# Moving the second half's normalization, keys, queries and values among attention's first row products, in an eight-core transformer block

## The chip, the cores and the metric

One Trainium2 chip, all 8 cores, one launch. Two cores share one of the four batch elements. Each core computes everything that precedes attention for the whole sequence of its batch element (1024 positions, 128 channels), and then attention and the last layer for its own half of the positions (512, in blocks of 128 that alternate between the two cores). No core talks to another. The metric is the device time of the slowest core in microseconds (us), as the median of several runs.

The engines are named as in the profile: PE (TensorE, matrix products), DVE (VectorE), ACT (ScalarE), POOL (GpSimd) and SP (SyncE, which here only issues DMAs). The array for products reads SBUF and writes PSUM, which has 8 banks of 512 float32 per partition. The engines run their own instruction streams in order and wait for each other by semaphores.

## What is computed

Four residual blocks follow each other: a time mix (RWKV) with its channel mix, an expert layer, causal self-attention, the same expert layer again. The part that the change touches is the attention:

```python
def _L0_attn_b_ref(x, Wq, bq, Wk, bk, Wv, bv, Wo, bo, gamma, beta, rel_bias):
    H, D = (16, 8)
    xn = (x - mu) * jax.lax.rsqrt(var + 1e-05) * gamma + beta
    q = (xn @ Wq.T + bq).reshape(Bx, Nx, H, D).transpose(0, 2, 1, 3)
    k = (xn @ Wk.T + bk).reshape(Bx, Nx, H, D).transpose(0, 2, 1, 3)
    v = (xn @ Wv.T + bv).reshape(Bx, Nx, H, D).transpose(0, 2, 1, 3)
    attn = jnp.einsum('bhnd,bhmd->bhnm', q, k) * scale
    attn = attn + rel[None]
    attn = jnp.where(mask, -jnp.inf, attn)
    attn = jax.nn.softmax(attn, axis=-1)
    out = jnp.einsum('bhnm,bhmd->bhnd', attn, v)
    out = out.transpose(0, 2, 1, 3).reshape(Bx, Nx, C)
    return out @ Wo.T + bo

x = x + _L0_attn_b_ref(_layernorm(x, axis=-1), ...)
x = x + _L0_ffn_ref(_layernorm(x, axis=-1), ...)
```

## The kernel before

**Stages.** Up to about 139 us the core runs the time mix, the channel mix and the first expert layer (`f1`) on tiles of 256 or 512 positions, in orders written out by hand for each engine. Then comes attention, and from about 240 us the last normalization and the second expert layer.

**Halves.** Attention works on two halves of the sequence, 512 positions each. For a half, `ln4` (class `Norm`) normalizes: PE centres (`pe_centre`: four float32 products of 256 columns, which the profile shows as 8 records of L261), ACT squares (L272), PE takes the mean of the squares (`pe_var`, L276, 2 records), ACT makes the factors by a logarithm and an exponential (L286, L293), DVE multiplies (`dve`, L303), ACT applies gamma and beta (L310) and writes `H`. From `H` PE makes keys (L1158), queries (L1178) and values (L1201). Keys and queries are each split into three bfloat16 parts: ACT rounds the first part (L1162; L1184 and L1185), DVE makes the other two (L1168 to L1173; L1190 to L1194). DMAs then lay the parts out by head in `KK`, `QL` and `QU`: SP sends the keys (`sp_keys`, 6 DMAs a half, L1229) and the query rows for `QU` (`sp_upper_queries`, 6 DMAs, L1240), POOL the second half's query rows for `QL` (`pool_queries`, 6 DMAs, L1240).

The first half's normalization, keys and queries are woven into the last steps of `f1`. The second half's centring and variance follow `f1` on PE, ahead of `pe_attention`; ACT's and DVE's parts of it follow there too.

**Events.** `pe_attention`, `dve_attention` and `act_attention` walk one list of events, `numbered`, and each takes from it what is its own. `pe_attention` begins with waits for the loads of the first half's keys and queries, of the relative bias rows and of the masks (`at_k_ld`, `at_q0_ld`, `at_q_ld`, `at_q2_ld`, `at_rel_ld`, `at_key_rows`).

- A *row product* (`piece`, L1288) multiplies queries by keys for one bank of 512 columns, only so that DVE can read the bank and take the maximum of every row (L1362, with the causal mask; L1365 without). There are 80 of them: 6 for each group of 4 heads in the first half (four of one 512-column product, two of two 256-column ones), 14 in the second.
- `part` and `max` make the negative maxima of a group, turn them on PE (L1294), copy them (L1382); SP sends them into the query rows (`sp_maxima`, L1261).
- `scores` are the products for a unit of two banks with the maxima included (L1314, the mask L1318), which ACT takes to the exponential (L1437); `pv` multiplies by the values (L1331).

Row products, maxima, keys, queries, the bias and the outputs share a ring of three PSUM banks (0, 4, 5): each waits until DVE has freed what stood there three ring items before. Values use bank 1; the second half's centring and variance use banks 6 and 7.

The table `entry` says ahead of which row product the second half's work is put into the list; the function `make_pieces` reads it:

```python
entry = {0: [("norm", 1)], 2: [("keys", 1)], 4: [("queries", 1)], 6: [("values", 0)], 9: [("values", 1)],
         13: [("bias", 0)]}
...
while made[0] < min(upto, len(pieces)):
    n = made[0]
    events.extend((kind, 0, arg) for kind, arg in entry.get(n, ()))
    events.append(("piece", *pieces[n]))
```

Here `norm` is DVE's multiplication alone. The first unit of scores comes behind row product 14 (counted from 0).

Of the kernel before, what the change touches and what calls it, by code (L numbers as in the profile page):

```python
# [97 lines left out]
def build(nc, x, w, out):  # L98
    with ExitStack() as ctx:
# [906 lines left out]
        def cut_work(n, dt=F32):  # L1006
# [33 lines left out]
        pieces = [(u, i) for u, (half, _) in enumerate(GROUPS) for i in range(len(ITEMS[half]))]  # L1040
        last_piece = [max(n for n, (v, _) in enumerate(pieces) if v == u) for u in range(len(GROUPS))]
        last_unit = [max(n for n, (v, _, _) in enumerate(UNITS) if v == u) for u in range(len(GROUPS))]
        entry = {0: [("norm", 1)], 2: [("keys", 1)], 4: [("queries", 1)], 6: [("values", 0)], 9: [("values", 1)],
                 13: [("bias", 0)]}
        events, made, late_maxima = [], [0], []

        def make_pieces(upto):
# [171 lines left out]
        def sp_keys(e, h):  # L1219
            if h == 0:  # L1220
                e.wait_ge(A["key_rows"], 16 * 3)
            for p in range(3):
                if p == 0:
                    e.wait_ge(A["k_hi"], h + 1)
                else:
                    e.wait_ge(A["k_split"], 3 * h + p + 1)
                for r in [r for r in range(TERMS) if K_PARTS[r] == p]:
                    dst = KK[r:QK_ROWS:TERMS].rearrange("p a b n -> p (a b) n")[:, :, h * CH:(h + 1) * CH]
                    e.dma_start(dst, K3[h][p]).then_inc(A["k_ld"], 16)  # L1229

        def lower_queries(h):
            return QL[:, :, :, h * HQ:(h + 1) * HQ]
# [17 lines left out]
        def sp_queries(e):  # L1250
            query_rows(e, 0, 1, lower_queries(0), A["q2_ld"])
# [5 lines left out]
        def sp_maxima(e, u):  # L1257
            half, g = GROUPS[u]
            e.wait_ge(A["mxt"], u + 1)
            for dst in (lower_queries(half)[MAX0:ROWS, g], QU[MAX0:ROWS, g])[:1 + half]:  # L1260
                e.dma_start(dst, MXT[u % 2][0:NMAX, :]).then_inc(nm_ld[u], 16)  # L1261
# [4 lines left out]
        def pe_attention(e):  # L1266
# [9 lines left out]
            for kind, u, arg, no in numbered:  # L1276
# [14 lines left out]
                elif kind == "max":  # L1291
                    e.wait_ge(A["n3"], u + 1)
                    for i in range(HS):
                        m = e.transpose(bk.bitcast(BF16)[0:NMAX, i * P:(i + 1) * P], N3[u % 2][:, i, :], at_col["ident16"])  # L1294
                    m.then_inc(A["ready"], 1)
                elif kind == "keys":
                    pe_keys(e, arg, bk, A["ready"])
                elif kind == "queries":
# [173 lines left out]
        @block.sync  # L1472
        def _(e):
            e.dma_start(tile(X, 0), tile(x, 0)).then_inc(s_x[0], 16)
            load_packed(e, "first")
            for c in range(1, NT):
                e.dma_start(tile(X, c), tile(x, c)).then_inc(s_x[c], 16)
            load_packed(e, "tm")
            load_packed(e, "f")
            load_packed(e, "cm")  # L1480
            load_packed(e, "rel")
            e.dma_start(w1_raw, w["W1"]).then_inc(s_w, 16)
            e.dma_start(w2_raw, w["W2"]).then_inc(s_w, 16)
            for g in ("bits", "at"):
                load_packed(e, g)
            sp_attention_early(e)
            sp_keys(e, 0)
            sp_queries(e)
            sp_keys(e, 1)
            sp_maxima(e, 0)  # L1490
            sp_upper_queries(e)
            for u in range(1, len(GROUPS)):
                sp_maxima(e, u)
            e.wait_ge(f2.added, f2.q0 + 1)
            e.dma_start(out, XO).then_inc(stored, 16)
            e.wait_ge(stored, 16)
# [63 lines left out]
        @block.tensor  # L1560
        def _(e):
            e.wait_ge(s_c["first"], 16)
            for stage, c in woven(
                    (ln1.pe_centre, 3.80, 6.30, 8.10, 12.22), (ln1.pe_var, 4.80, 7.30, 11.70, 23.60),
                    (tm.pe_kvr, 8.62, 13.10, 18.35, 29.67), (pe_rel, 16.18, 17.32, 21.43, 22.56),
                    (tm.pe_out, 25.41, 34.16, 37.62, 46.63), (ln2.pe_centre, 27.73, 36.74, 42.62, 54.85),
                    (ln2.pe_var, 29.16, 38.17, 47.15, 56.49), (cm.pe_r, 32.76, 41.59, 50.70, 59.47),
                    (cm.pe_hidden, 34.68, 43.86, 52.27, 61.80), (cm.pe_out, 39.37, 48.64, 57.41, 70.00),
                    (ln3.pe_centre, 43.34, 51.75, 64.26, 73.97), (ln3.pe_var, 45.92, 54.33, 66.58, 76.00),
                    (f1.pe_logits, 55.37, 57.01, 73.57, 79.19),  # L1570
                    (f1.pe_z, 60.51, 65.02, 67.10, 68.49, 72.06, 82.49, 83.88, 85.57), (f1.pe_turn, 63.86, 85.17),
                    (f1.pe_spread, 64.80, 66.36, 69.78, 73.35, 75.78, 82.27, 86.86),
                    (f1.pe_y, 74.49, 76.51, 77.90, 79.59, 80.98)):
                stage(e, c)
            f1.pe(e, {9: [(ln4.pe_centre, 0)], 11: [(ln4.pe_var, 0)], 14: [(pe_keys, 0)], 15: [(pe_queries, 0)]}, F1_LOOP)
            ln4.pe_centre(e, 1)
            ln4.pe_var(e, 1)
            pe_attention(e)
            ln5.pe(e)
            for c in range(NOWN // TC):  # L1580
                f2.pe_logits(e, c)
            f2.pe(e)
# [148 lines left out]
```

## Time and profile before

| | before |
|---|---|
| median of 3 runs | 279.53 us (279.02 to 280.94) |
| profiled execution | 279.41 us |
| its span, slowest core (6) | 277.6 us |
| spans of the 8 cores | 274.0 to 277.6 us |
| mean granted clock, core 6 | 0.931 |
| PE, DVE, ACT busy | 84%, 70%, 59% of the span |
| first row product, core 6 | 148.26 us |
| first score product, core 6 | 163.71 us |

The span runs from the first to the last instruction of the core. Busy shares are means over stages with different limits. In the timelines a row has its start, its busy time, the engine, the line of the code, the operation, the tile written and those read, the shape, how many instructions are merged, and in brackets how long the engine was idle ahead of it and what ended that. Records of matrix products overlap a little, as their ends are modelled; the chain of waits shows the time by which each moves the work on.

### The profile page before, as it was taken

How to read it: one execution, taken by the hardware profiler on the slowest of the kernel's cores; microseconds unless marked ns; L12 is line 12 of the kernel's file. 1: busy time of each engine (PE TensorE's matmuls, PEld its weight loads, DVE VectorE, ACT ScalarE, POOL GpSimd, SP SyncE). 2: the span in 40 equal slices, each digit the busy share in tenths (PEclk: the TensorE clock that was granted, in tenths of full speed). 3: DMA queues.
4: the chain of work that ended last, by engine and by line, in shares of the span. 5: the costliest groups of instructions: out<-in, count | busy, mean ns of one | idle time of the engine just before them, and what ended most of it. 6: DMA issues, size and time to landing. Idle time of an engine off the chain costs nothing.

```text
span 277.6 us, 4047 instructions; the slowest of 8 cores (274.0 to 277.6 us)
## 1 busy us (share of the span) xinstructions
PE 231.8 (84%) x1373; PEld 150.6 (54%) x1373; DVE 195.0 (70%) x454; ACT 163.1 (59%) x266; POOL 72.3 (26%) x76
## 2 busy tenths in 40 slices
PE   4698396677799999899945979999898899779995
PEld 2474164455667877677621535555354555456772
DVE  0479997855578989877933889898878600166875
ACT  3576874556679748667722224555465678247871
POOL 1016684924422139960010530000000000020042
PEclk9999577979999999999996689999999999779999
DMA  5970000000000059211150630000000000000001
GB/s 103 321 242 0 2 0 2 0 0 0 0 0 2 1 123 200 64 55 56 37 151 14 150 72 11 1 2 2 4 0 4 1 5 2 1 0 0 2 0 38
DMA packets 8793, 11.57 MB, mean 42 GB/s; under 512 B 916, under 2 KB 6836, under 8 KB 8516
## 3 DMA queue, kind: packets, MB, share of 16 engines
q1 hardware_dynamic: 8028, 10.65, 14.5%
q0 software_dynamic: 336, 0.46, 0.9%
q8 instruction: 11, 0.18, 0.3%
q10 hardware_dynamic: 408, 0.20, 0.3%
q14 instruction: 10, 0.08, 0.1%
HBM read 6.77 MB, written 0.26 MB: 25 GB/s over the span
## 4 chain that ended last, share of the span: by engine, by line
PE 49%; DVE 25%; issue 10%; ACT 6%; DMA 5%; POOL 2%; SPq 1%; DVEq 0%; ACTq 0%
PE pair L1331 7%; PE pair L1314 5%; DVE work L1362 4%; PE pair L1288 4%; PE pair L785 4%; PE pair L786 3%; PE pair L787 3%; PE pair L878 3%; PE pair L870 3%; PE pair L871 3%; DVE gated_lo L845 2%; PE pair L559 2%; DMA c_tm<-in_tm 2%; DMA QL<-c_tm 2%; PE pair L796 2%
## 5 line engine op out<-in xcount | busy, mean ns | idle before, releaser
L1437 ACT ACTIVATE under_gated<-pair 128x1024 f32<-128x1024 f32 x40 | 40.3, 1023 | 33.2 <-PE pair L1314 33.0
L1362 DVE CUSTOM_DVE_ANT_0 work<-pair,c_at 128x512 bf16<-128x512 f32 (+1 forms) x64 | 32.4, 553 | 7.9 <-PE pair L1288 7.4
L818 DVE TENSOR_TENSOR work<-work,pair 128x1024 f32<-128x1024 f32 (+1 forms) x25 | 29.4, 1178 | 10.8 <-PE pair L796 7.3
L807 ACT ACTIVATE work<-pair,c_f 128x512 f32<-128x512 f32 x48 | 30.1, 681 | 7.0 <-PE pair L787 6.8
L827 ACT ACTIVATE gated_hi<-work 128x1024 fp32r<-128x1024 f32 (+1 forms) x25 | 25.4, 1025 | 9.0 <-DVE work L818 6.3
L845 DVE TENSOR_TENSOR gated_lo<-work,gated_hi 128x1024 fp32r<-128x1024 f32 (+1 forms) x23 | 30.2, 1318 | 0.6 <-ACT gated_hi L827 0.4
L1288 PE MATMUL pair<-KK,QL 110*128 110x512 bf16 (+1 forms) x64 | 22.3, 397 | 6.7 <-DMA QL<-c_tm 4.4
L1314 PE MATMUL pair<-QL,KK 112*128 112x256 bf16 (+1 forms) x128 | 23.1, 267 | 0.4 <-DMA QU<-work 0.4
L870 PE MATMUL pair<-gated_hi,w_hi 128*128 128x512 f32 x48 | 23.0, 478 | 0.0
L668 POOL TENSOR_TENSOR h_lo<-X,h_hi 128x256 fp32r<-128x256 f32 x2 | 1.4, 724 | 82.1 <-ACT h_hi L664 82.1
L1331 PE MATMUL pair<-under_gated,VS 128*32 128x256 f32 (+1 forms) x384 | 22.3, 350 | 0.1
L785 PE MATMUL pair<-h_hi,w_hi 128*128 128x512 f32 x48 | 21.0, 437 | 0.9 <-issue 0.8
L1365 DVE TENSOR_REDUCE work<-pair 128x1 f32<-128x512 f32 x32 | 20.5, 684 | 1.1 <-PE pair L1288 0.7
L786 PE MATMUL pair<-h_lo,w_hi 128*128 128x512 f32 x48 | 19.5, 406 | 0.0
L787 PE MATMUL pair<-h_hi,w_lo 128*128 128x512 f32 x48 | 19.5, 405 | 0.0
L871 PE MATMUL pair<-gated_hi,w_lo 128*128 128x512 f32 x48 | 18.9, 394 | 0.0
L878 PE MATMUL pair<-gated_lo,w_hi 128*128 128x512 f32 x48 | 15.5, 405 | 0.2
L1288 PEld LDWEIGHTS pair<-KK,QL 110*128 110x128 bf16 x64 | 5.9, 104 | 16.2 <-DVE work L1362 8.4
L1314 PEld LDWEIGHTS pair<-QL,KK 112*128 112x128 bf16 x128 | 11.7, 100 | 5.5 <-ACT under_gated L1437 1.1
L400 PE MATMUL pair<-H,KK 128*128 128x256 f32 x48 | 13.5, 439 | 0.6 <-DVE work L459 0.6
L1331 PEld LDWEIGHTS pair<-under_gated,VS 128*32 128x32 f32 x384 | 9.7, 109 | 7.6 <-issue 3.6
L1318 PE MATMUL pair<-c_bits 128*128 128x128 bf16 x64 | 13.5, 224 | 0.0
(209 smaller groups left out, 487.3 us busy)
## 6 DMA issues: line engine op xcount, KB each, us to landing
QL<-in_W SPq DMA_DIRECT2D x2, 1024.0 KB, 11.2
KK<-in_key_rows SPq DMA_DIRECT2D x1, 2048.0 KB
KK<-under_h SPq DMA_DIRECT2D x12, 128.0 KB
QL<-REL SPq DMA_DIRECT2D x12, 80.0 KB
c_at<-in_at SPq DMA_DIRECT2D x1, 641.0 KB, 13.0
c_cm<-in_cm SPq DMA_DIRECT2D x1, 640.0 KB, 8.2
X<-in_x SPq DMA_DIRECT2D x4, 128.0 KB, 3.6
QU<-REL SPq DMA_DIRECT2D x12, 40.0 KB
```

The source lines that it names most:

```text
L785: e.matmul(ps[:, k, :], w1_hi[:, ex, ks], h_hi[:, at], start=True, stop=False)
L786: e.matmul(ps[:, k, :], w1_hi[:, ex, ks], h_lo[:, at], start=False, stop=False)
L787: m = e.matmul(ps[:, k, :], w1_lo[:, ex, ks], h_hi[:, at], start=False, stop=True)
L807: ins = e.activation(R[s % 2][:, k, :], self.z_ps[s % 2][:, k, :], ACT.Relu, bias=at_col["b1"][:, ex * HB + k:ex * HB + k + 1])
L818: e.tensor_tensor(HGT[s % 2][:, ks, :], R[s % 2][:, ks, :], self.g_ps.unsqueeze(1).to_broadcast([P, ks.stop - ks.start, CH]), ALU.mult).th ...
L845: e.tensor_tensor(HG_LO[:, s % NHG, ks, :], HGT[s % 2][:, ks, :], HG_HI[:, s % NHG, ks, :].bitcast(F32), ALU.subtract).then_inc(made, 1)
L870: e.matmul(yb, w2_hi[:, ex, k, :], HG_HI[:, s % NHG, k, :], start=False, stop=False)
L1288: m = e.matmul(bk[:, c0:c0 + n], query_columns(half, g, j, k0 >= CH, slot * P, P)[0:MAX0], KK[0:MAX0, g, j, k0:k0 + n], start=True, stop=T ...
L1314: m = e.matmul(ps[:, c0:c0 + n], KK[0:ROWS, g, j, kb * P:(kb + 1) * P], query_columns(half, g, j, kb >= 4, q0, n)[0:ROWS], start=True, sto ...
L1331: m = e.matmul(PVB[32 * j:32 * j + 32, q0:q0 + n], VS[:, g, v0:v0 + 32], PR[unit_no[u, arg, i] % NPR][:, b, c0:c0 + n], start=(kb == 0), s ...
L1362: ins = e.tensor_tensor_reduce(dump[no % 2][i][:, 0:n], bk[:, c0:c0 + n], at_col["mask"][:, CH - n:], 1.0, 1e8 * NEG, ALU.add, ALU.max, dst)
L1437: e.activation(PR[n % NPR], s_ps[n % 2][:, :, :], ACT.Exp).then_inc(A["exps"], 1)
```

## The change

The table `entry` is rewritten, so that the second half's work stands behind more row products; centring and variance become events of this list (`centre`, `variance`) and are no longer called ahead of `pe_attention`; `sp_maxima(0)` stands ahead of `sp_keys(1)` on SP. ACT's own code is unchanged, its order follows the list. No instruction is added or removed.

```diff
--- before.py
+++ after.py
@@ -1040,8 +1040,8 @@
         pieces = [(u, i) for u, (half, _) in enumerate(GROUPS) for i in range(len(ITEMS[half]))]
         last_piece = [max(n for n, (v, _) in enumerate(pieces) if v == u) for u in range(len(GROUPS))]
         last_unit = [max(n for n, (v, _, _) in enumerate(UNITS) if v == u) for u in range(len(GROUPS))]
-        entry = {0: [("norm", 1)], 2: [("keys", 1)], 4: [("queries", 1)], 6: [("values", 0)], 9: [("values", 1)],
-                 13: [("bias", 0)]}
+        entry = {0: [("centre", 1)], 2: [("variance", 1)], 6: [("norm", 1)], 8: [("values", 0)], 10: [("keys", 1)],
+                 12: [("queries", 1)], 13: [("values", 1)], 16: [("bias", 0)]}
         events, made, late_maxima = [], [0], []
 
         def make_pieces(upto):
@@ -1293,6 +1293,10 @@
                     for i in range(HS):
                         m = e.transpose(bk.bitcast(BF16)[0:NMAX, i * P:(i + 1) * P], N3[u % 2][:, i, :], at_col["ident16"])
                     m.then_inc(A["ready"], 1)
+                elif kind == "centre":
+                    ln4.pe_centre(e, arg)
+                elif kind == "variance":
+                    ln4.pe_var(e, arg)
                 elif kind == "keys":
                     pe_keys(e, arg, bk, A["ready"])
                 elif kind == "queries":
@@ -1486,8 +1490,8 @@
             sp_attention_early(e)
             sp_keys(e, 0)
             sp_queries(e)
+            sp_maxima(e, 0)
             sp_keys(e, 1)
-            sp_maxima(e, 0)
             sp_upper_queries(e)
             for u in range(1, len(GROUPS)):
                 sp_maxima(e, u)
@@ -1573,8 +1577,6 @@
                     (f1.pe_y, 74.49, 76.51, 77.90, 79.59, 80.98)):
                 stage(e, c)
             f1.pe(e, {9: [(ln4.pe_centre, 0)], 11: [(ln4.pe_var, 0)], 14: [(pe_keys, 0)], 15: [(pe_queries, 0)]}, F1_LOOP)
-            ln4.pe_centre(e, 1)
-            ln4.pe_var(e, 1)
             pe_attention(e)
             ln5.pe(e)
             for c in range(NOWN // TC):
```

On PE, where `f1` ends and attention begins, the order before, with the semaphores that each row waits for (L261 centring, L276 variance, L1288 row product, L1158 keys):

```order
L261 MATMUL pair<-X,c_at 128x2x128 [waits f1_added,c_at_loaded]
L261 MATMUL pair<-X,c_at 128x2x128 x3
L276 MATMUL pair<-RS,c_first 128x512 [waits ln1_squared]
L1288 MATMUL pair<-KK,QL 128x512 [waits at_q2_ld,at_q_ld,f1_gated,at_q0_ld,at_k_split,at_k_ld,at_q_f32,at_rel_ld,at_key_rows]
L1288 MATMUL pair<-KK,QL 128x512
L1158 MATMUL pair<-H,c_at 128x512 [waits ln1_affined]
```

and with the change:

```order
L261 MATMUL pair<-X,c_at 128x2x128 [waits f1_gated,at_q2_ld,at_k_split,at_q_ld,at_q_f32,at_q0_ld,c_at_loaded,at_k_ld,f1_added,at_rel_ld,at_key_rows]
L261 MATMUL pair<-X,c_at 128x2x128 x3
L1288 MATMUL pair<-KK,QL 128x512 x2
L276 MATMUL pair<-RS,c_first 128x512 [waits ln1_squared]
L1288 MATMUL pair<-KK,QL 128x512
L1288 MATMUL pair<-KK,QL 128x512 [waits at_free]
```

The waits for the loads have moved from the first row product to centring, and two row products stand ahead of the variance.

On DVE at the same place, before (L303 the multiplication of the normalization, L1362 reads of row products, L1168 to L1173 the split of the second half's keys):

```order
L1194 TENSOR_TENSOR c_tm<-XP,c_tm 128x256
L303 TENSOR_TENSOR LNL<-pair,RS 128x512
L1362 ISA work<-pair,c_at 128x512
L1362 ISA work 128x1
L1362 ISA work<-pair,c_at 128x512
L1362 ISA work 128x1
L1168 SCALAR_TENSOR_TENSOR XP<-pair,c_first,under_h 128x512
```

and with the change, where all reads of row products have the line L1366, the last two reads of row product 5 and the first of row product 6, then the rows around the keys:

```order
L1366 ISA work<-pair,c_at 128x256
L1366 ISA work 128x1
L303 TENSOR_TENSOR LNL<-pair,RS 128x512
L1366 ISA work<-pair,c_at 128x512
L1366 ISA work 128x1
...
L1386 COPY work<-pair 8x256
L1168 SCALAR_TENSOR_TENSOR XP<-pair,c_first,under_h 128x512
L1171 CAST under_h<-XP 128x512
```

The multiplication has moved behind six row products, and the keys' split behind ten and behind the copy of the first maxima (L1386, before L1382).

On SP (L1229 the second half's keys, L1261 maxima, L1240 query rows), as a piece of the difference:

```order
 L1240 DMA QL<-c_tm 8x16x256 x2
+L1261 DMA QL<-work 2x4x256
 L1229 DMA KK<-under_h 8x16x512 x6
-L1261 DMA QL<-work 2x4x256
 L1240 DMA QU<-c_cm 8x16x256 x6
```

The first maxima now leave ahead of the keys, and the query rows still follow behind both.

## Rows read from the trace of the kernel before

**Rows 1.** The page's first line, and its shares of the chain of waits by engine.

```profile
span 277.6 us, 4047 instructions; the slowest of 8 cores (274.0 to 277.6 us)
...
PE 49%; DVE 25%; issue 10%; ACT 6%; DMA 5%; POOL 2%; SPq 1%; DVEq 0%; ACTq 0%
```

**Rows 2.** Timeline of PE, core 6: start, busy us, line, shape, idle before and its releaser.

```profile
140.13 1.97 PE L261 MATMUL pair<-X,c_at 128*128 128x256 f32 x8 [1.29 <-DVE X L885]
142.78 1.12 PE L276 MATMUL pair<-RS,c_first 128*128 128x512 f32 x2 [0.69 <-ACT RS L272]
148.26 1.01 PE L1288 MATMUL pair<-KK,QL 110*128 110x512 bf16 x2 [4.35 <-DMA QL<-c_tm]
...
153.13 1.22 PE L1178 MATMUL pair<-H,c_at 128*128 128x256 f32 x2 [1.30 <-DVEq L1373]
...
163.71 0.27 PE L1314 MATMUL pair<-QL,KK 112*128 112x256 bf16 x1
...
169.60 0.28 PE L1314 MATMUL pair<-QL,KK 112*128 112x256 bf16 x1
```

**Rows 3.** Chain of waits: start, us by which the work moved on, engine, tile, line.

```profile
119.76 1.73 PE pair L261 x8
...
127.48 0.86 PE pair L276 x2
...
149.27 1.71 PE pair L1158 x2
```

**Rows 4.** Timeline of DVE, core 6, from the normalization to the first maxima's copy.

```profile
145.32 0.69 DVE L303 TENSOR_TENSOR LNL<-pair,RS 128x512 f32<-128x512 f32 x1 [4.22 <-ACT RS L293]
148.88 0.69 DVE L1362 CUSTOM_DVE_ANT_0 work<-pair,c_at 128x512 bf16<-128x512 f32 x1 [2.87 <-PE pair L1288]
...
151.80 0.75 DVE L1168 SCALAR_TENSOR_TENSOR XP<-pair,c_first,under_h 128x512 f32<-128x512 f32 x1 [1.61 <-PE pair L1288]
...
155.34 0.42 DVE L1190 TENSOR_TENSOR XP<-XP,c_cm 128x256 f32<-128x256 f32 x1 [0.38 <-ACT XP L1185]
...
156.47 0.42 DVE L1362 CUSTOM_DVE_ANT_0 work<-pair,c_at 128x256 bf16<-128x256 f32 x1
...
157.84 0.69 DVE L1362 CUSTOM_DVE_ANT_0 work<-pair,c_at 128x512 bf16<-128x512 f32 x1
...
159.59 0.69 DVE L1362 CUSTOM_DVE_ANT_0 work<-pair,c_at 128x512 bf16<-128x512 f32 x1 [0.26 <-DVE work L1418]
...
160.82 0.28 DVE L1382 COPY work<-pair 8x256 bf16<-8x256 bf16 x1
```

**Rows 5.** Stretches, core 6: us, busy PE, PEld, DVE, ACT, POOL; clock, DMA share, GB/s.

```profile
148.00:149.00 1.00, 0.74 (x2) 0.47 (x3) 0.12 (x1) 0.00 (x0) 0.00 (x0) 0.50 0.00 0
157.00:158.00 1.00, 0.93 (x5) 0.19 (x4) 1.00 (x7) 0.57 (x4) 1.00 (x3) 0.75 0.77 178
158.00:159.00 1.00, 1.00 (x7) 0.81 (x8) 1.00 (x4) 0.21 (x2) 1.00 (x2) 1.00 1.01 175
160.00:161.00 1.00, 0.43 (x3) 0.16 (x4) 1.00 (x5) 0.30 (x2) 0.92 (x2) 1.00 0.48 71
```

**Rows 6.** Timeline of ACT, core 6: the square of the second half's normalization.

```profile
142.13 0.60 ACT L272 ACTIVATE RS<-pair 128x512 f32<-128x512 f32 x1 [3.73 <-PE pair L261]
```

**Rows 7.** DMA issues of the stretch 150 to 172, core 6: KB each, us to landing.

```profile
KK<-under_h SPq DMA_DIRECT2D x6, 128.0 KB
QL<-c_cm POOLq DMA_DIRECT2D x6, 64.0 KB, 4.0
QU<-c_cm SPq DMA_DIRECT2D x6, 64.0 KB
```

**Rows 8.** Timeline of SP's DMA issues, core 6.

```profile
151.73 3.89 SPq L1229 DMA_DIRECT2D KK<-under_h  x6
...
161.85 3.90 SPq L1240 DMA_DIRECT2D QU<-c_cm  x6
166.13 21.61 SPq L1261 DMA_DIRECT2D QL<-work  x4
```

## The prediction

> **What bounds the kernel now.** I read the cores and the span first, then the chain of waits, then the timelines of TensorE (PE), VectorE (DVE) and ScalarE (ACT) around the place of the edit. The profiled execution took 279.41 us, of which the span is 277.6 [rows 1]; 1.8 us lie around it, and I take them as unchanged. The median of the runs shown is 279.53, so the profiled execution stands 0.1 below it, and the sum can be read against either.
>
> The chain has PE for half of the span and DVE for a quarter [rows 1], but the edit touches only the stretch from 139 to about 164 us, between the first expert layer and the first score product. Three things are to be seen there.
>
> First, PE has nothing to do. Its row at 148.26 is the first row product of attention, and it ended an idle time of 4.35 us that a load of the first half's queries ended [rows 2]. Inside the longer gap ahead of it stand the two rows that the change moves: centring of the second half at 140.13 and its variance at 142.78 [rows 2]. Had they not been there, PE would have been idle from 138.84 (140.13 less its 1.29 of idle) to 148.26, which is 9.4 us. The rest of that normalization lay in the gap too: DVE multiplied at 145.32 [rows 4], three microseconds before the first row product. So before the change this work costs nothing; its cover is the wait for the load.
>
> Second, from 148.88 on DVE sets the pace. It reads one bank after another; between its first read and the first score product at 163.71 its long idles are 1.61 (for the second half's key product and its first rounding) and 0.38 (for the queries) [rows 2, 4].
>
> Third, PE's granted clock is 0.50 in the slice from 148 to 149, which is the 1.2 GHz level, and it comes back to 2.4 GHz inside the slice 157 to 158, after PE had worked without a break since 153.13 [rows 2, 5]. The same shape of two 512-column float32 products takes 0.86 at the upper level and 1.71 at the lower one [rows 3].
>
> **The change part by part.** Row products are counted from 0, in the order in which DVE reads them.
>
> *Centring (4 products, 8 records).* In the changed order its row carries every wait that the first row product carried, the query loads among them, and stands ahead of it. It can no more run in the gap. At the upper level the same eight records took 1.73 [rows 3]; at the lower, by the ratio above, 3.46. PE will have been idle for 9.4 us instead of 4.35, and after 4.35 the clock was already down, so I take the lower level. The first row product starts at 148.26 + 3.46 = 151.72, DVE's first read at 148.88 + 3.46 = 152.34. Cost **+3.46**. The other end is 1.73.
>
> The Trainium skill, "TensorE: Matmul & The Clock Gate", section "Part 1: The HAM clock gate", says the same of the cause: the throttled state is the default and activity releases it. By that rule alone the centring pays for the restart, which agrees with the 0.50 here; what it would give further on is a rival below.
>
> *Variance (1 product, 2 records).* It stands between row products 1 and 2 and waits for ACT's square. Before, centring began at 140.13 and at 1.73 ended at 141.86; the square began at 142.13 and the variance at 142.78 [rows 2, 3, 6], so 0.27 and 0.65 later. After: square at 151.99, ready at 152.64. Row products 0 and 1 hold PE for 1.01 [rows 2], to 152.73, so the variance waits for nothing and runs 152.73 to 154.44 at the lower level (1.71). Row product 2 follows, and DVE reads it 0.62 after its start (148.88 less 148.26), at 155.06. DVE had done its first two at 152.34 + 1.31 (148.88 to 151.80 less 1.61) = 153.65. It stands idle for **+1.41**; at the upper level the variance ends 0.85 sooner and the idle is 0.56.
>
> *Normalization on DVE.* One multiplication of 0.69 [rows 4] leaves the free gap and enters DVE's busy stretch: **+0.69**. Its factors are no new wait: they came 1.68 after the variance's end (142.78 + 0.86 to 145.32), so at 156.12, and DVE is in row products 2 to 5 until 155.06 + 1.31 + 1.37 (156.47 to 157.84 for the pair of short banks [rows 4]) = 157.74.
>
> *Keys behind row product 9 and the first maxima.* Product, ACT's rounding and DVE's start lay 2.53 apart (149.27 to 151.80) at the lower clock, 1.68 at the upper (0.85 less). The product now waits for the bank of row product 8, which DVE frees at its end (159.59 + 0.69 in the old times); until the maxima's copy ends (160.82 + 0.28) DVE has 0.82 of other work. The wait becomes 0.86 or 1.71 where it was 1.61: **-0.75**, or +0.10.
>
> *Queries behind row product 11.* 2.21 from product to DVE (153.13 to 155.34) at the lower clock, 1.59 at the upper; row products 10 and 11 cover 1.37 of it. The wait is 0.22 or 0.84 where it was 0.38: **-0.16**, or +0.46.
>
> *Values, bias and SP.* The values run on PE between reads that DVE is still doing, and ACT has no exponential before the first scores; the bias only changes place. All of it lies under DVE's reads, and costs at most a row product's delay, 0.4, if that cover is gone. SP sends the first maxima before the keys: they wait for nothing behind them any more, but the first score product stands behind row product 14 in both orders, so an earlier landing releases nothing. SP's queue behind them holds six key loads and six query loads, and POOL's six query loads and then its copy of the own rows. All move back by the slip; the second half's first row product comes nine row products and three units of scores later and moves back as far.
>
> **Sum.** 3.46 + 1.41 + 0.69 - 0.75 - 0.16 = 4.65. For keys and queries I take the upper clock, since centring, two row products and the variance then make a stretch of unbroken work as the one before 157 was. With both at the lower it is 6.12 (a fall is possible: PE is busy 0.43 of the slice 160 to 161 when it only feeds DVE [rows 5]); with the variance at the upper too, 3.80. Behind the first scores every wait is for something made in this stretch, so I let the whole slip go to the end: 279.41 + 4.65 = **284.1**.
>
> **Rivals.**
>
> *The clock never falls, or centring is cheap.* Centring at 1.73 and the variance at the upper level: 3.80 - 1.73 = 2.1, so 281.5, within 1% of before. It decides if PE runs centring at clock 1.00 at 148. Against it: the 0.50 in that slice after a shorter idle.
>
> *The clock comes back early.* By the page named above, unbroken activity lifts the throttle, and centring with what follows it is such a batch. As a mechanism of this kernel: the variance and all behind it at the upper level, 3.80, 283.2. The rows bear it out in part, since the clock did come back after unbroken work; I count it into the forecast's range.
>
> *The weave pays.* What it takes off the path are the two waits of DVE, 1.61 and 0.38, against 0.69 for the multiplication: 279.41 - 1.30 = 278.1. It needs centring and variance to cost nothing, so PE would have to run them before the query loads land. It decides at PE's row of centring: before 148 or after. The order speaks against it, since the loads' waits stand on that row. If the slip were partly made up behind the scores, the time would lie between this and the forecast.
>
> *The second maxima come late.* Six key loads of 128 KB and twelve query loads of 64 KB [rows 7], 1.5 MB, went out from 151.73 to 165.75, the key loads and the last six query loads ten microseconds apart [rows 8]; now the key loads start when the keys are rounded, near 162, and both batches of query loads follow at once. At 175 KB per us [rows 5] they need 8.8 us, to about 172. The second maxima's 4 KB were sent at 166.13 and used by 169.60 [rows 2, 8], at most 3.47 later; now they are sent near 170.8, while the others still move, and are due at 174.2. If they leave only at 172 they come 1.3 late: 285.4. The Trainium skill, "Trainium Kernel Development and Optimization", section "Key Constraints", says that the queues of SP, ACT and POOL share the same 16 engines and interleave; the share of 1.01 in the slice 158 to 159, with SP's and POOL's loads out, agrees.
>
> **How the numbers follow.** Slower by the sum with its clock variants (283.2 to 285.5): 0.66. Late second maxima or keys and queries at the lower clock on top (285.4 to 286.4): 0.19. Cheap centring or a slip partly made up (279 to 282.3): 0.12. The weave pays: 0.03. About 1%, 2.8 us, is what a measurement of this kernel can tell from no change. So slower 0.84, same 0.13, faster 0.03. The range is 281.5 (cheap centring) to 286.4 (6.12 with 0.9 of the late maxima).
>
> **What would show it.** Right: PE has no row between 138.9 and 148; centring starts near 148.3 with 3.4 us at clock 0.50; DVE's first read near 152.3; an idle of about 1.4 before row product 2; the first score product near 167.5 to 168. Wrong: centring before 147, a first read near 149 or 150.5, or a first score late by 4 and an end that is not.

## The result, and the profile after

The changed kernel takes 287.76 us (median of 4 runs, 286.58 to 287.80) where the kernel before took 279.48 in the same comparison: a ratio of 1.0277, interval 1.0231 to 1.0323. It is slower, as predicted, but by 8.3 us and not by 4.6, and the time lies above the predicted range. Here and below a median is of all runs of a kernel, while ratios and their intervals leave out the few slow ones, in which the cores of a die ran at a lower granted clock.

The profiled execution took 286.58 us. The page's first line, the shares of its chain of waits and one row of its costliest groups (busy us, mean ns | idle ahead and what ended it):

```profile
span 284.7 us, 4048 instructions; the slowest of 8 cores (279.9 to 284.7 us)
...
PE 49%; DVE 22%; issue 10%; DMA 7%; ACT 6%; POOL 3%; SPq 1%; DVEq 0%; ACTq 0%; POOLq 0%
...
L1318 PE MATMUL pair<-QL,KK 112*128 112x256 bf16 (+1 forms) x128 | 22.6, 263 | 2.9 <-DMA QL<-work 2.4
```

Against [rows 1] DMA has gone from 5% to 7% of the chain and DVE from 25% to 22%. The last row names what is new: the score products (L1318 now, L1314 before) wait for a DMA of the maxima into `QL`. In what follows the end of `f1` is the start of its last row on DVE (L885): 140.41 on the slowest core, 0, and 139.30 on core 6 before. Timeline of PE on core 0:

```profile
149.69 3.75 PE L261 MATMUL pair<-X,c_at 128*128 128x256 f32 x8 [9.72 <-DMA QL<-c_tm]
153.24 1.04 PE L1288 MATMUL pair<-KK,QL 110*128 110x512 bf16 x2
154.13 1.12 PE L276 MATMUL pair<-RS,c_first 128*128 128x512 f32 x2
...
168.30 0.27 PE L1318 MATMUL pair<-QL,KK 112*128 112x256 bf16 x1
...
174.35 0.27 PE L1294 MATMUL pair<-c_bits,work 128*8 128x128 bf16 x2 [0.52 <-DVEq L1425]
177.04 0.28 PE L1318 MATMUL pair<-QL,KK 112*128 112x256 bf16 x1 [2.42 <-DMA QL<-work]
...
178.19 1.93 PE L1335 MATMUL pair<-under_gated,VS 128*32 128x256 f32 x16
```

The free gap is empty now (9.72 idle), and centring runs behind it, as foreseen in the prediction. The second group's first score product stands at 177.04, behind an idle of 2.42 for its maxima; the same product before, at 169.60, waited for nothing [rows 2]. DVE in the same stretch (L1366 is the read of a row product):

```profile
153.91 0.69 DVE L1366 CUSTOM_DVE_ANT_0 work<-pair,c_at 128x512 bf16<-128x512 f32 x1 [11.69 <-PE pair L1288]
...
155.51 0.69 DVE L1366 CUSTOM_DVE_ANT_0 work<-pair,c_at 128x512 bf16<-128x512 f32 x1 [0.29 <-PE pair L1288]
...
158.12 0.69 DVE L303 TENSOR_TENSOR LNL<-pair,RS 128x512 f32<-128x512 f32 x1
...
163.13 0.75 DVE L1168 SCALAR_TENSOR_TENSOR XP<-pair,c_first,under_h 128x512 f32<-128x512 f32 x1 [1.20 <-ACT under_h L1162]
...
166.67 0.42 DVE L1190 TENSOR_TENSOR XP<-XP,c_cm 128x256 f32<-128x256 f32 x1 [0.22 <-ACT XP L1185]
```

SP's DMA issues on that core, DVE's copy of the second maxima, and the chain of waits where it passes through them:

```profile
161.96 0.68 SPq L1261 DMA_DIRECT2D QL<-work  x1
163.06 3.93 SPq L1229 DMA_DIRECT2D KK<-under_h  x6
167.03 3.89 SPq L1240 DMA_DIRECT2D QU<-c_cm  x6
```

```profile
170.73 0.27 DVE L1386 COPY work<-pair 8x256 bf16<-8x256 bf16 x1
```

```profile
171.03 5.96 DMA QL<-work
176.99 0.05 issue
177.04 0.28 PE pair L1318
```

The second half's keys leave SP at 163.06, 22.7 us behind the end of `f1`; before it was 12.4 (151.73 [rows 8] less 139.30). The upper queries follow at once, where there were ten microseconds from one to the other. The 4 KB of the second maxima are copied by 171.00 and sent at 171.03, so SP's issuing does not hold them up; but they need 5.96 us to arrive. The stretches of core 0 (us, busy time of PE, PEld, DVE, ACT, POOL; granted clock, DMA share, GB/s):

```profile
149.00:150.00 1.00, 0.31 (x1) 0.34 (x2) 0.00 (x0) 0.00 (x0) 0.00 (x0) 0.50 0.00 0
154.00:155.00 1.00, 1.00 (x3) 0.40 (x3) 1.00 (x3) 0.08 (x1) 0.00 (x0) 0.94 0.00 0
...
165.00:167.00 2.00, 1.87 (x7) 1.10 (x6) 1.78 (x10) 0.84 (x2) 0.13 (x1) 0.50 0.52 161
169.00:171.00 2.00, 1.16 (x9) 0.74 (x10) 1.75 (x8) 0.85 (x1) 1.96 (x4) 1.00 0.76 140
171.00:173.00 2.00, 2.00 (x19) 1.39 (x18) 1.85 (x11) 0.87 (x2) 1.92 (x3) 1.00 0.72 134
173.00:175.00 2.00, 1.10 (x10) 0.54 (x8) 1.75 (x7) 1.35 (x2) 0.71 (x2) 1.00 0.58 121
175.00:177.00 2.00, 0.00 (x0) 0.00 (x0) 0.90 (x5) 0.00 (x0) 0.00 (x0) 1.00 0.16 33
177.00:178.00 1.00, 0.96 (x10) 0.85 (x10) 0.25 (x1) 0.00 (x0) 0.00 (x0) 1.00 0.01 4
178.00:179.00 1.00, 1.00 (x11) 0.40 (x12) 1.00 (x7) 0.70 (x1) 0.00 (x0) 0.51 0.00 0
179.00:180.00 1.00, 1.00 (x12) 0.19 (x4) 0.21 (x2) 0.32 (x1) 0.00 (x0) 0.50 0.06 16
```

and one stretch of core 6 before:

```profile
167.00:168.00 1.00, 1.00 (x6) 0.59 (x5) 1.00 (x7) 0.07 (x1) 0.00 (x0) 0.63 0.02 4
```

Two things are to be seen. From 165 to 175 the loads keep the DMA engines half to three quarters busy, where before next to nothing was left of them after 167. And after the wait the clock falls to 0.50, so the 16 products of L1335 at 178.19 take 1.93, and not the 1.07 that they take below where the clock stays up.

So the loss has two places. The timelines of all 8 cores measure both: the *first part* from the end of `f1` to the first score product, the *second part* from there to the first row product that uses the second half's upper queries. Behind that everything is as before (60.7 us to the last normalization in both kernels). Medians over the 8 cores, with the lowest and highest:

| kernel | first part, us | second part, us | wait for second maxima |
|---|---|---|---|
| before | 24.64 (24.09 to 24.93) | 15.03 (14.99 to 15.29) | none |
| after | 27.91 (26.43 to 28.44) | 18.28 (15.96 to 19.25) | 1.52 to 2.57 |

That is +3.27 and +3.25, 6.5 together. The slowest cores of the two profiled executions stand 7.1 us apart (284.7 less 277.6), as the spread has grown: the second part now differs by over 3 us between cores, the spans by 4.8 (3.6 before), and the metric takes the slowest core. The remaining 1.2 of the 8.3 lie between the profiled execution, which was the fastest of its kernel (286.58), and the median (287.76).

### The profile page after: what moved, and what is told of

Read it like the earlier page. It is cut to its first block, busy times and chain, and to the rows that moved or that the text cites. A ratio compares the mean times of both kernels' runs of the same rounds, so it can differ in the third digit from the quotient of the medians.

```text
span 284.7 us, 4048 instructions; the slowest of 8 cores (279.9 to 284.7 us)
## 1 busy us (share of the span) xinstructions
PE 231.2 (81%) x1373; PEld 151.7 (53%) x1373; DVE 195.4 (69%) x454; ACT 163.1 (57%) x266; POOL 72.5 (25%) x76
## 4 chain that ended last, share of the span: by engine, by line
PE 49%; DVE 22%; issue 10%; DMA 7%; ACT 6%; POOL 3%; SPq 1%; DVEq 0%; ACTq 0%; POOLq 0%
PE pair L1335 7%; PE pair L1318 5%; PE pair L785 4%; PE pair L1288 3%; PE pair L787 3%; PE pair L786 3%; PE pair L878 3%; DVE work L1366 3%; PE pair L870 2%; PE pair L871 2%; DVE gated_lo L845 2%; DMA c_tm<-in_tm 2%; DMA QL<-c_tm 2%; DMA QL<-work 2%; PE pair L559 2%
## 5 line engine op out<-in xcount | busy, mean ns | idle before, releaser
L1366 DVE CUSTOM_DVE_ANT_0 work<-pair,c_at 128x512 bf16<-128x512 f32 (+1 forms) x64 | 32.5, 553 | 18.1 <-PE pair L1288 17.4
L1318 PE MATMUL pair<-QL,KK 112*128 112x256 bf16 (+1 forms) x128 | 22.6, 263 | 2.9 <-DMA QL<-work 2.4
L1335 PE MATMUL pair<-under_gated,VS 128*32 128x256 f32 (+1 forms) x384 | 23.2, 360 | 0.1
L1288 PE MATMUL pair<-KK,QL 110*128 110x512 bf16 (+1 forms) x64 | 20.9, 374 | 2.2 <-DVE work L1366 2.0
L400 PE MATMUL pair<-H,KK 128*128 128x256 f32 x48 | 15.9, 499 | 0.6 <-DVE work L459 0.6
L1318 PEld LDWEIGHTS pair<-QL,KK 112*128 112x128 bf16 x128 | 11.5, 99 | 7.8 <-DMA QL<-work 2.6
L400 PEld LDWEIGHTS pair<-H,KK 128*128 128x128 f32 x48 | 12.4, 262 | 4.4 <-issue 1.8
L1335 PEld LDWEIGHTS pair<-under_gated,VS 128*32 128x32 f32 x384 | 9.9, 111 | 7.9 <-issue 4.1
L261 PE MATMUL pair<-X,c_at 128*128 128x256 f32 x16 | 5.6, 515 | 9.7 <-DMA QL<-c_tm 9.7
```

The costliest lines, as they stand in the source:

```text
L400: last = e.matmul(ps, self.WM[:, m, half, :], src, start=(half == 0), stop=(half == 1), skip_group_check=True)
L1288: m = e.matmul(bk[:, c0:c0 + n], query_columns(half, g, j, k0 >= CH, slot * P, P)[0:MAX0], KK[0:MAX0, g, j, k0:k0 + n], start=True, stop=T ...
L1318: m = e.matmul(ps[:, c0:c0 + n], KK[0:ROWS, g, j, kb * P:(kb + 1) * P], query_columns(half, g, j, kb >= 4, q0, n)[0:ROWS], start=True, sto ...
L1335: m = e.matmul(PVB[32 * j:32 * j + 32, q0:q0 + n], VS[:, g, v0:v0 + 32], PR[unit_no[u, arg, i] % NPR][:, b, c0:c0 + n], start=(kb == 0), s ...
L1366: ins = e.tensor_tensor_reduce(dump[no % 2][i][:, 0:n], bk[:, c0:c0 + n], at_col["mask"][:, CH - n:], 1.0, 1e8 * NEG, ALU.add, ALU.max, dst)
```

## The experiments

The first four put back one cost, the other, and both. The ratios are to the kernel before, whose median was 280.06 to 280.20 in these comparisons.

**Centring and variance back in the gap (gap).** The changed kernel, with these two as before:

```diff
-        entry = {0: [("centre", 1)], 2: [("variance", 1)], 6: [("norm", 1)], 8: [("values", 0)], ...
+        entry = {6: [("norm", 1)], 8: [("values", 0)], ...
...
+            ln4.pe_centre(e, 1)
+            ln4.pe_var(e, 1)
             pe_attention(e)
```

> The changed kernel, with centring and variance of the second half back ahead of attention's waits; multiplication, keys, queries, values and SP's order stay as changed. Theory A (two costs that add: work taken out of a free gap, and second-half loads that now collide with the second maxima): DVE's first read 0.6 us after PE's start instead of 4.2, the first score some 4 us sooner than in the changed kernel, but the wait of the second group's scores for its maxima stays at 1.5 to 2.6; 283 to 284.5 us. Theory B (the gap and the restart at the lower clock are all of it): 280 to 281 us and no wait for the maxima.

284.09 us, 1.0136 [1.0101, 1.0172]: 3.9 us of the loss are gone. The first part is 23.38, which is 1.26 *shorter* than before, and near the 1.30 of the prediction's rival "The weave pays". But the two waits of DVE which that rival takes off are not both gone. On core 6:

```profile
157.80 0.75 DVE L1168 SCALAR_TENSOR_TENSOR XP<-pair,c_first,under_h 128x512 f32<-128x512 f32 x1 [1.20 <-ACT under_h L1162]
```

DVE waits 1.20 to 1.65 for the keys on the eight cores, where it was 1.61 [rows 4], and only the wait for the queries (0 to 0.38 before) is at most 0.05. On five cores the first score also comes with two fewer reads of row products ahead of it on DVE (16 instead of 18), and those reads then stand behind it. The second part stays at 18.67, with waits of 1.84 to 2.56.

**One line of SP's order in the kernel before (spswap).**

```diff
+            sp_maxima(e, 0)
             sp_keys(e, 1)
-            sp_maxima(e, 0)
             sp_upper_queries(e)
```

> The kernel before with one edit: SP sends the first maxima ahead of the second half's keys. Nothing of the compute moves; the key loads leave at 161.8 instead of 151.7, directly ahead of the upper queries, and the second maxima behind both near 170. If a second half's load that leaves late makes the second maxima late by itself: a wait of 2 us or more at the second group's scores, which before has none, and 282 to 284 us. If only the first stretch matters: 279.5 us.

284.72 us, 1.0159 [1.0116, 1.0203]: 4.5 us from this line alone. The first part is that of before (24.51), the second 18.23. SP on its core 0, then the PE row of the second group's scores (L1314 here) and the clock behind it:

```profile
162.15 0.68 SPq L1261 DMA_DIRECT2D QL<-work  x1
162.88 3.91 SPq L1229 DMA_DIRECT2D KK<-under_h  x6
```

```profile
173.68 0.28 PE L1314 MATMUL pair<-QL,KK 112*128 112x256 bf16 x1 [2.87 <-DMA QL<-work]
```

```profile
175.00:176.00 1.00, 1.00 (x11) 0.41 (x13) 0.92 (x6) 0.58 (x1) 0.00 (x0) 0.50 0.00 0
```

The keys, computed as early as in the kernel before, stand in SP's queue behind the first maxima and leave 23.1 us behind the end of `f1` (139.76 on this core), as late as in the changed kernel, where they are also computed late. What follows is the same: a wait (2.06 to 2.87 on the eight cores), then the granted clock at 0.50.

**The second maxima ahead of the upper queries (max1first).** The changed kernel, with

```diff
+            sp_maxima(e, 1)
             sp_upper_queries(e)
-            for u in range(1, len(GROUPS)):
+            for u in range(2, len(GROUPS)):
```

> The changed kernel; SP sends the second maxima ahead of the six upper-query loads instead of behind them. If the engines are full with the second half's loads when the maxima leave: with 0.4 MB less ahead of them the wait of the second group's scores falls from 1.5 to 2.6 us to below 1; the upper queries leave some 4 us later, and a wait of 0 to 2 us may show at the first row product of the second half, which reads their semaphore; 284.5 to 286.5 us. If the volume ahead of them is not the cause: the wait stays, 288 us or more.

283.00 us, 1.0098 [1.0073, 1.0124], better than expected: 5.0 us of the loss are gone. The first part keeps its 27.86, the second is 15.44, and no core waits. SP on core 0, then PE:

```profile
169.07 0.68 SPq L1261 DMA_DIRECT2D QL<-work  x1
169.79 3.90 SPq L1240 DMA_DIRECT2D QU<-c_cm  x6
```

```profile
172.58 0.28 PE L1318 MATMUL pair<-QL,KK 112*128 112x256 bf16 x1
...
174.40 1.07 PE L1335 MATMUL pair<-under_gated,VS 128*32 128x256 f32 x16
```

The same 4 KB, sent ahead of the six loads, are used 3.51 us later without a wait, and L1335 runs in 1.07.

**Both undone (gapmax1).** The edits of gap and of max1first together.

> Centring and variance back in the gap, and the second maxima ahead of the upper queries on SP; the later places of multiplication, keys, queries and values stay. If the two costs are all: first score 23 to 23.9 us behind the first expert layer's end (24.6 before), wait for the second maxima below 1 us, 279 to 281 us; where the upper queries are not late, 278.5.

280.51 us, 1.001 [0.9985, 1.0035]: no loss is left that can be told. The first part is 23.44, the second 15.75. The two costs explain the result; by the metric they overlap, since undone one at a time they give back 3.9 and 5.0, and together 7.5 by the ratios. No core waits any more, and of the 1.2 by which the first part is shorter than before the second takes back 0.7; the remaining half microsecond is too little for this measurement to tell.

**How much of each cost is the clock (held, heldwait).** Both add idle products to the changed kernel, into banks that are written again before anybody reads them: 9 float32 products in the gap (held), 10 bfloat16 products ahead of the second group's first score (heldwait).

```diff
+            e.wait_ge(f1.gated, f1.steps)
+            for _ in range(9):
+                e.matmul(bank[7], at_col["ident"], at_col["mask"], ...)
             pe_attention(e)
```

```diff
+                    if b == 0 and u == 1 and no_unit == first_unit[u]:
+                        e.wait_ge(A["vs"], 2)
+                        for _ in range(10):
+                            e.matmul(PVB, at_col["ident16"], REL3[0][:, 0, :], ...)
```

> The changed kernel with 9 idle float32 products on PE in the gap ahead of attention (they write a bank that nobody reads before it is written again). Theory A: the clock stays at 1.00, centring takes 1.7 us instead of 3.5, DVE's first read comes 2.0 to 2.4 us after PE's start, the wait for the second maxima stays; 285 to 286 us. Theory B (the clock is all of it): 280 to 281 us. If the clock cost nothing: 287.8 us.

> The changed kernel with ten idle bfloat16 products of 512 columns (2.2 us at the upper clock) on PE ahead of the second group's first score product, where it waits for the maxima. If the fall of the clock behind the wait costs by itself: clock 1.00 behind it, the first product with the values takes 1.0 us and not 1.9, the time from first score to the first row product with the upper queries falls by about 1 us where the wait is 2 us or more; 286.5 to 287 us. If it costs nothing: 287.8 or more.

held takes 285.50 us, 1.0211 [1.0187, 1.0234]: 1.8 us less by the ratios. PE on its core 2, where the clock was 1.00 at 148:

```profile
138.55 7.89 PE L1582 MATMUL pair<-c_at,c_cm 128*128 128x512 f32 x18
148.22 1.97 PE L261 MATMUL pair<-X,c_at 128*128 128x256 f32 x8 [1.78 <-DMA QL<-c_tm]
```

Centring takes 1.97 there instead of 3.75. From centring's start to DVE's first read it takes 2.22 on this core, 4.2 on every core of the changed kernel whose starting row is recorded, and 0.62 from the first row product to that read before [rows 2, 4]. So of the 3.6 that were added about 2.0 are the clock and 1.6 the products themselves. On cores 0 and 4 of held the time from centring's start to the read is still 3.75 and 3.56, behind an idle of 2.15 and 2.06 where the other six cores had 1.32 to 1.83: the idle work did not keep the clock up everywhere.

heldwait takes 285.22 us, 1.0184 [1.0155, 1.0212]: 2.6 less, more than the 1 that was expected. The second part is 16.96 instead of 18.28, though the maxima come as late as ever. Core 6:

```profile
172.08 2.11 PE L1314 MATMUL pair<-REL,c_bits 128*128 128x512 bf16 x9 [0.16 <-ACT under_gated L1445]
174.56 0.28 PE L1322 MATMUL pair<-QL,KK 112*128 112x256 bf16 x1 [0.37 <-DMA QL<-work]
...
175.66 1.07 PE L1339 MATMUL pair<-under_gated,VS 128*32 128x256 f32 x16
```

The idle work fills the wait, and the products behind it run at the upper clock. So of the 3.25 in the second part about 1.3 is the clock behind the wait, and about 2 the wait. Why the metric gains twice as much as the median core was not tested.

**Is it SP's queue or the engines behind it? (actmax, gapact).** The second maxima are sent from ACT's queue, behind the first exponential, in the changed kernel (actmax) and with centring back in the gap (gapact):

```diff
+                    if n == 0:
+                        sp_maxima(e, 1)
...
-            for u in range(1, len(GROUPS)):
+            for u in range(2, len(GROUPS)):
```

> The changed kernel; only the second maxima (4 KB) are sent from ACT's queue, behind its first exponential, instead of SP's, where six query loads stand ahead of them. If they are late because they stand in SP's queue behind those loads: the wait of the second group's scores (1.5 to 2.6 us) falls below 0.5, no fall of the clock behind it, the time from the first score to the first row product with the upper queries goes from 16 to 19 us back to 15 to 15.5; 283.5 to 284.5 us. If the engines that all queues share are simply full: the wait stays above 1 us, 286 to 288 us.

> Both costs undone together: centring and variance back in the gap, second maxima from ACT's queue; the later places of multiplication, keys, queries and values stay. If the two costs are all and add: first score 23 to 23.9 us behind the first expert layer's end as in the kernel with the gap filled (24.6 before), then 15 to 15.5 to the first row product with the upper queries; 278.5 to 279.5 us, at or below the kernel before. If a third cost is left: 281 us or more.

actmax takes 287.79 us, 1.027 [1.0228, 1.0313], the same as the changed kernel, and waits of 0.73 to 2.48 remain. On core 3, ACT and then PE:

```profile
170.75 0.69 ACTq L1261 DMA_DIRECT2D QL<-work  x1
```

```profile
176.30 0.28 PE L1318 MATMUL pair<-QL,KK 112*128 112x256 bf16 x1 [1.97 <-DMA QL<-work]
```

No load stands ahead of it on ACT's queue, and still it takes 5.55 us from issue to use. Its packets in the trace show that the data itself waits, and not only the signal of its arrival: the 8 packets of 512 bytes on ACT's queue run from 175.30 to 175.60, while the last of SP's loads run out (175.68). In max1first the same 8 packets start 1.37 us behind their issue at 169.07, with POOL's query loads in flight. So the place in SP's queue is not what delays it; SP's loads in flight are, from another queue too. At what stage they hold it up the trace does not say. The Trainium skill, "Trainium Kernel Development and Optimization", section "Key Constraints", says that the queues of SP, ACT and POOL feed the same 16 engines and interleave; this run agrees as far as another queue gained nothing, but an even turn for a 4 KB transfer it does not show.

gapact missed its expectation: 281.24 us, 1.0063 [1.0032, 1.0095], 2 us better than gap by the ratios, but its waits (1.81 to 2.70) and its second part (18.45) are those of gap. The two profiled executions, from which these are read, stand only 0.16 us apart (282.42 and 282.58), so they cannot show where the 2 us of the other runs come from; that is open.

**Keys and queries earlier, centring still behind the loads (early).** The changed kernel with

```diff
+        entry = {0: [("centre", 1)], 2: [("variance", 1)], 4: [("norm", 1)], 5: [("keys", 1)], 7: [("queries", 1)],
+                 8: [("values", 0)], 10: [("values", 1)], 13: [("bias", 0)]}
...
+            sp_keys(e, 1)
             sp_maxima(e, 0)
-            sp_keys(e, 1)
```

> The changed kernel with centring and variance still behind the loads' waits, but the multiplication behind 4 row products, keys behind 5, queries behind 7, values behind 8 and 10, bias behind 13, and SP's keys ahead of the first maxima as before. Theory A: first read still 4.2 us after PE's start, no wait for the second maxima, 283 to 284.5 us. Theory B: as slow as the changed kernel, 287 to 288 us, since the gap is as empty.

287.56 us, 1.0275 [1.0233, 1.0317]: as slow, for another reason. The second part is 14.61 without the late second maxima, which was right; the first grows to 30.94. PE and DVE on core 7:

```profile
157.70 1.10 PE L1158 MATMUL pair<-H,c_at 128*128 128x512 f32 x2 [2.51 <-ACT H L310]
```

```profile
159.62 0.75 DVE L1168 SCALAR_TENSOR_TENSOR XP<-pair,c_first,under_h 128x512 f32<-128x512 f32 x1 [2.23 <-PE pair L1288]
```

The key product comes so close behind the multiplication that it waits 2.51 for ACT's gamma and beta. The first scores also wait on most cores, by 0.2 to 1.0, for the first maxima, which now stand behind the keys on SP. No theory had these two, and they are not all of the 3 us: on core 7 DVE also waits 1.06 at 167.87 for a row product, behind six microseconds at clock 0.50 (161 to 167).

**More work into the gap instead of less (ahead, keysfront, keyfront).** All three start from the kernel before and move the second half's products *into* the free gap: key and query product, with the load waits behind them (ahead, in the ring; keysfront, in banks 7 and 6), or the key product alone (keyfront). The core of keyfront:

```diff
-        entry = {0: [("norm", 1)], 2: [("keys", 1)], 4: [("queries", 1)], ...
+        entry = {0: [("norm", 1)], 2: [("keys", 1), ("queries", 1)], 4: [("qsplit", 1)], ...
...
+            pe_keys(e, 1, bank[7], A["k_mm"])
             pe_attention(e)
```

Here `keys` is ACT's and DVE's part alone, `queries` PE's and ACT's in bank 6, and `qsplit` DVE's.

> The opposite of the change: the kernel before, with the second half's key and query products ahead of the first row product and PE's waits for the first half's loads moved behind them, to the first row product (the second half's key loads count on a semaphore of their own). Theory A (work in the gap is free): DVE's waits of 1.61 and 0.38 us vanish, its first read comes near 152 but nothing stalls it afterwards; 277.5 to 278.5 us. Rival (DVE's pace takes it back): 279 to 280 us.

> A version that uses the gap instead of emptying it: the kernel before, with the second half's key and query products on PE right behind the variance, ahead of the loads' waits, in the two banks that centring and variance have left; DVE splits keys behind row product 1 and queries behind 3 as before. ACT has rounded both before DVE wants them. DVE's waits of 1.61 and 0.38 go, and PE's 1.30 with them: 277.5 to 278.5 us. If PE's half clock or DVE's pace takes it back: 279.5 to 280.

> As the version with both products in the gap, but the gap takes the key product alone; the query product stands behind row product 1, in the bank that centring has left, and DVE splits the queries behind row product 3. The first row product is then held up by at most one key product. DVE's first read 9.6 to 10.2 us behind the first expert layer's end, its wait of 1.61 for the keys gone, first score 23.2 to 23.8 us behind it (24.6 before); 278.3 to 279.2 us. If it is held up as much as with both: 279.5 us.

ahead takes 279.89 us, 0.9992 [0.9973, 1.0011], keysfront 279.53, 0.9976 [0.9952, 1.0001]: no gain that can be told, as the rivals of the two had it. DVE's first read comes 13.55 and 11.01 behind the end of `f1` instead of 9.59, since two products at the lower clock overrun the gap, so what the later waits give is paid at the start; the first part is 24.58 and 24.26. keyfront takes 278.91 us, 0.995 [0.9927, 0.9974], as expected: half a percent faster than the kernel before, and the interval just leaves out no change. Its profiled execution was its fastest (277.43). On its core 2, PE and DVE:

```profile
146.29 2.07 PE L1158 MATMUL pair<-H,c_at 128*128 128x512 f32 x2 [3.01 <-ACT H L310]
148.16 1.06 PE L1288 MATMUL pair<-KK,QL 110*128 110x512 bf16 x2
149.01 1.06 PE L1178 MATMUL pair<-H,c_at 128*128 128x256 f32 x2
```

```profile
150.06 0.75 DVE L1168 SCALAR_TENSOR_TENSOR XP<-pair,c_first,under_h 128x512 f32<-128x512 f32 x1
```

The key split stands behind DVE's second read without the idle of 1.61 [rows 4], the first read is 10.16 behind `f1`, and the first part is 23.07: 1.57 less than before.

## Why the prediction was right in sign and wrong in size

**The gap and the centring: right.** On core 0 PE has no row between 139.97 and 149.69, and centring runs at 0.50. On core 6, which the sum was made for, the first read moved from 148.88 [rows 4] to 152.49: +3.61 where the prediction had +3.46. held shows that the clock and the products share this about equally.

**The variance: too high.** The prediction took the lower clock for it and an idle of 1.41. On core 0 the slice from 154 to 155 has 0.94, so the clock came back about where centring and two row products end, and DVE waited 0.29, on core 6 too. The variant with the upper clock (0.56) was nearer.

**Multiplication, keys, queries: right within half a microsecond, one of them by luck.** 0.69 with no idle ahead; 1.20 for the keys (0.86 predicted, 1.61 before); 0.22 for the queries, as predicted, but not in the way predicted. The query product ran at the lower clock (1.22 on PE, at 164.47 on core 0), and DVE's split began 2.20 behind its start and not 1.59; it only came to the same wait because the product started while DVE still had 0.5 of the keys' split to do. The measured terms give 3.61 + 0.29 + 0.69 - 0.41 - 0.16 = 4.0. On core 6 the first score came at 167.36 (167.5 to 168 predicted), +3.65; the median over the cores is +3.27. So the stretch that the sum covered cost about one microsecond less than the 4.65 it gave; the variance alone is 1.12 less.

**The step that failed** is the one on SP's queue: "All move back by the slip; the second half's first row product comes nine row products and three units of scores later and moves back as far", and from it "I let the whole slip go to the end". The keys' loads moved back by ten microseconds behind `f1`, not by the slip of 3.5. The row product that reads them was indeed not what suffered; the second maxima, sent behind them, were. The prediction knew the place, had the keys leave near 162 there, and set it aside as a rival, at +1.3 on top. On core 6, for which it was worked out, the PE row and the chain are:

```profile
174.99 0.28 PE L1318 MATMUL pair<-QL,KK 112*128 112x256 bf16 x1 [1.66 <-DMA QL<-work]
```

```profile
169.74 5.20 DMA QL<-work
```

The maxima left at 169.74 (170.8 predicted) and were used at 174.99 (174.2 on time, 175.5 late). That the late one is so near is two errors that partly cancel. The rate of 175 KB per us came from one slice of 1 us [rows 5]; the 1.5 MB moved at 142 KB per us on this core (163 to 174) and at 136 on core 0 (164 to 175.5), so they took 11 to 11.5 us and not 8.8. And the 3.47 put behind them was the time from issue to use in the kernel before, where the packets of these 4 KB had ended 1.42 behind their issue. What was too low is the price. The wait is 1.66 on this core and up to 2.57 on others, not 1.3, and it was priced at its length alone: behind it the clock fell, which heldwait puts at another 1.3. The second part cost 3.25 at the median, spswap 4.5 and max1first 5.0 by the metric, which takes the slowest of cores that lose unequally.

**The weave pays: not borne out.** gap's first part is 1.26 shorter, and the rival had 1.30, but that is luck: the rival takes DVE's waits of 1.61 and 0.38 off whole, and in gap 1.20 to 1.65 of the first is left. With both costs undone (gapmax1) the woven order is not faster than the kernel before. In the change as it was made, centring stands behind the load waits, which is the row at which this rival said that it is decided.

## What to carry to other kernels

A row of an order that looks free pays for its place: work in a gap that waits for a load costs nothing until it is put behind that wait. When loads are moved, list what is sent *behind* them, to any queue, and who waits for that, and take their rate from the whole burst and not from its best slice. A wait on PE is priced with the products behind it at the lower clock where rows show that the clock falls there, and on several cores by the slowest of them.

## What was not expected of the hardware

A transfer of 4 KB took 5.96 us behind loads in flight, with the DMA engines 72, 58 and 16% busy in its three stretches of 2 us, and 5.55 from a queue that held no load; sent ahead of the last six loads it was there within 3.51. A half-busy share did not mean room for it. The share was 0.52 from 165 to 167 on core 0, where the keys' loads moved alone; whether such loads keep only some of the 16 engines busy the views do not tell. The granted clock was still 1.00 through an idle of 2.42 us and in the slice of the restart, and then 0.50 for some three microseconds of full work (178 to 181 on core 0): the price of the wait comes behind it, where the row that waited no longer shows it. And moving one SP line of 4 KB ahead of six loads cost 4.5 us, about as much as taking centring and variance out of the free gap (3.9).
